# Rope squares added by GpSimd, norm sums of k and q side by side, and three stretches reordered, in an attention and mixture layer on eight cores

### What is the reference?

```python
def attn(hidden_states, ...):                    # x after a layer norm, T = 2048, 16 heads
    q = rmsnorm(hidden_states @ q_a_w, q_a_ln_w) @ q_b_w          # per head: 128 own + 64 rope
    kv_raw = hidden_states @ kv_a_w
    kv_latent = rmsnorm(kv_raw[..., :512], kv_a_ln_w)
    k_rope = kv_raw[..., 512:].reshape(B, T, 16, 64)
    kv = (kv_latent @ kv_b_w).reshape(B, T, 16, 256)              # k_nope, v
    k = jnp.concatenate([k_nope, k_rope], axis=-1)
    scores = jnp.einsum('bqhd,bkhd->bhqk', q, k) * scale          # causal
    return (softmax(scores) @ v) @ o_w
def ffn(h, Wr, U, V, attr, Wa):
    g = softmax(h @ Wr.T) * top2_mask; g = g / (g.sum() + 1e-8)
    out = einsum('bts,btsr,srh->bth', g, einsum('bth,shr->btsr', h, U), V)
    return out * (0.9 + 0.2 * (g @ sigmoid(attr @ Wa[0])))
x = x + attn(layernorm(x)); x = x + ffn(layernorm(x))
```

### What does the change do?

In words. A rope square is now 64 rows high, goes to a buffer of its own, and GpSimd adds it into the own square of the same part; the norm sum reads the result, four products for k and four for q, with `nk` directly ahead of `nq`. k's and q's squares have buffers apart. In the first head `qr` and `qn` stand ahead of `v`, and the step table gives the first step more of the next head's work. In the opening the x tiles 4 to 7 are loaded behind weight tiles 5, 6, 7 and 9 (before: 2, 4, 6 and 8). At the end the router of the last rows is split so that the small steps that release TensorE come ahead of output additions, and the last two rows of tiles are stored in two and three pieces (before: one and four).

```diff
-TR_AT = ((5, 7, 9, 10), (4, 6, 8, 10), (), ())
-LN_AT = ((0, 5, 7, 9), (0, 2, 4, 6), (0, 2, 4, 6), ())
+X_BEHIND = (5, 6, 7, 9)
+TR_AT = ((6, 7, 9, 10), (4, 6, 8, 10), (), ())
+LN_AT = ((4, 6, 8, 9), (0, 2, 4, 6), (0, 2, 4, 6), ())
...
     if h == 0:
-        order = kn + v[:1] + qr + nk + qn + v[1:2] + nq + v[2:]
+        order = kn + qr + qn + v[:2] + norms + v[2:]
     elif h == NH - 1:
-        order = qn + kn[:2] + nq + kn[2:] + v[:1] + nk + v[1:]
+        order = qn + kn + v[:1] + norms + v[1:]
     elif qr:
-        order = qr[:1] + kn + qr[1:] + nk + qn + v[:1] + nq + v[1:]
+        order = qr[:1] + kn + qr[1:] + qn + v[:1] + norms + v[1:]
...
+        if h == 0:
+            goal = max(goal, own[0] + FIRST_FILL)
         while todo and (spent + done < goal or n == LAST_FILL):
             num, kind, whose, part, size, ns = todo[0]
+            if kind == "nk" and table[n] or todo[0][1] == "v" and table[n] and table[n][-1][1] == "nq":
+                break
...
             for w in range(14):
                 pool_load_wab(e, w)
-                if w in (2, 4, 6, 8):
-                    c = 3 + w // 2
+                if w in X_BEHIND:
+                    c = 4 + X_BEHIND.index(w)
                     wait_h(e, c - 4)
                     load_xa(e, c)
...
                         e.tensor_tensor(dg, dg, B(O_KEEP, 128), ALU.mult).then_inc(
                             S["mask_rdy"], 1)
+                    for _, kind, whose, part, _, end, size in FILL[h][n]:
+                        if end == size and kind in ("kn", "qn"):
+                            pool_add_squares(e, whose, kind, part)
...
+        def pool_add_squares(e, h, kind, part):
+
+            u = sq_count(h, kind, part)
+            r0, r1 = 64 * (h % 2), 64 * (h % 2) + 64
+            e.wait_ge(S["sq_rdy"], 2 * u + 2)
+            own = B(sq_at(kind, part), 512, r0, r1)
+            e.drain()
+            e.tensor_tensor(own, own, B(A_RSQ + 512 * (u % 2), 512, r0, r1), ALU.add).then_inc(
+                S["sa_rdy"], 1)
+            e.drain()
...
-                    e.wait_ge(S["sq_rdy"], sq_done(whose, kind))
+                    e.wait_ge(S["sa_rdy"], 8 * (whose + 1))
...
-                    rope, t = divmod(k, 4)
-                    ones = O_OH + 32 * b if rope and kind == "nq" else O_ONES
-                    m = e.matmul(PB(bank, 0, 512, 32 * t, 32 * t + 32), B(ones, 32),
-                                 B(A_SQ + 2048 * rope + 512 * t, 512), start=(rope == 0),
-                                 stop=(rope == 1), skip_group_check=True)
+                    m = e.matmul(PB(bank, 0, 512, 32 * k, 32 * k + 32), B(O_ONES, 32),
+                                 B(sq_at(kind, k), 512), start=True, stop=True,
+                                 skip_group_check=True)
...
-            dve_q_sum(e, 47)
             for num, (kind, whose, part, _, _) in enumerate(GROUPS[0]):
                 dve_proj(e, num, kind, whose, part)
+                if num == 0:
+                    dve_q_sum(e, 47)
+                if kind == "qr":
+                    dve_k_squares(e, whose, part)
...
             dve_router(e, i - 1)
+            dve_router_max(e, i)
             dve_out(e, i - 2, 3)
-            dve_router(e, i)
-            e.drain()
-            for c in (i - 1, i):
-                for g in range(4):
-                    dve_out(e, c, g)
+            dve_router_z(e, i)
+            for g in range(4):
+                dve_out(e, i - 1, g)
+            dve_router_gate(e, i)
+            e.drain()
+            for g in range(4):
+                dve_out(e, i, g)
...
+        def dve_squares(e, h, kind, part, own, rope):
+
+            u = sq_count(h, kind, part)
+            r0, r1 = 64 * (h % 2), 64 * (h % 2) + 64
+            if part == 0 and h >= 1:
+                e.wait_ge(S["pj_pe"], place(h - 1, "nq") + 1)
+            a = B(own + 512 * part, 512)
+            e.tensor_tensor(B(sq_at(kind, part), 512), a, a, ALU.mult).then_inc(S["sq_rdy"], 1)
+            if u >= 2:
+                e.wait_ge(S["sa_rdy"], u - 1)
+            a = B(rope + 512 * part, 512, r0, r1)
+            e.tensor_tensor(B(A_RSQ + 512 * (u % 2), 512, r0, r1), a, a, ALU.mult).then_inc(
+                S["sq_rdy"], 1)
```

More of the change, by code:

```diff
@@ L30 @@
 O_ONES = 256
-O_OH = 384
 O_ATTRB = 448
@@ L64 @@
 A_OW = 75008
+A_RSQ = 103680
 NP = 6
@@ L112 @@
         "wq0", "wq1", "wr0", "wr1", "wkv0", "wkv1", "kr_in0", "kr_in1",
-        "pj_pe", "pj_ev", "sq_rdy", "bp_rdy", "bl_act", "bs_act",
+        "pj_pe", "pj_ev", "sq_rdy", "sa_rdy", "bp_rdy", "bl_act", "bs_act",
         "bias_rdy", "s_pe", "exp_act", "mask_rdy", "pv_pe", "at_ev", "at_st0",
@@ L162, in proj_groups @@
     v = [("v", h, t) for t in range(4)]
-    nk, nq = [("nk", h, 0)], [("nq", h, 0)]
+    norms = [("nk", h, 0), ("nq", h, 0)]
     if h == 0:
-        order = kn + v[:1] + qr + nk + qn + v[1:2] + nq + v[2:]
+        order = kn + qr + qn + v[:2] + norms + v[2:]
     elif h == NH - 1:
-        order = qn + kn[:2] + nq + kn[2:] + v[:1] + nk + v[1:]
+        order = qn + kn + v[:1] + norms + v[1:]
     elif qr:
-        order = qr[:1] + kn + qr[1:] + nk + qn + v[:1] + nq + v[1:]
+        order = qr[:1] + kn + qr[1:] + qn + v[:1] + norms + v[1:]
     else:
-        order = kn + qn[:1] + nk + qn[1:] + v[:1] + nq + v[1:]
-    size = {"kn": (4, 216), "qn": (12, 216), "qr": (12, 216), "v": (16, 57), "nk": (8, 110),
-            "nq": (8, 110)}
+        order = kn + qn + v[:1] + norms + v[1:]
+    size = {"kn": (4, 216), "qn": (12, 216), "qr": (12, 216), "v": (16, 57), "nk": (4, 150),
+            "nq": (4, 150)}
     return [(kind, at, t, *size[kind]) for kind, at, t in order]
@@ L179, with sq_count @@
 LAST_FILL = 38
+FIRST_FILL = 2000
 def place(h, kind):
     return G_BASE[h] + max(n for n, g in enumerate(GROUPS[h]) if g[0] == kind)
-def sq_done(h, kind):
-    first = "nq" if h == NH - 1 else "nk"
-    return 14 * h + (14 if kind != first else 8 if first == "nq" else 6)
+def sq_count(h, kind, part):
+    own = [g[:3] for g in GROUPS[h] if g[0] in ("kn", "qn")]
+    return 8 * h + own.index((kind, h, part))
 def fill_table(h):
@@ L225 @@
 O_FIRST, O_LAST = 2, NS
+LAST_PIECES = (((0, 2), (2, 4)), ((0, 2), (2, 3), (3, 4)))
 def first_out_table():
@@ L413, in sync_program @@
                     c = i - 2
-                    if c < NTC - 1:
+                    if c < NTC - 2:
                         e.wait_ge(S["out_ev"], 4 * (c + 1))
@@ L418, in sync_program @@
                     else:
-                        for g in range(4):
-                            e.wait_ge(S["out_ev"], 4 * c + g + 1)
-                            e.dma_start(out[128 * c:128 * (c + 1), 512 * g:512 * g + 512],
-                                        XRG(c, g)).then_inc(S[f"out_st{c % NX}"], 16)
+                        for a, b in LAST_PIECES[c - (NTC - 2)]:
+                            e.wait_ge(S["out_ev"], 4 * c + b)
+                            e.dma_start(out[128 * c:128 * (c + 1), 512 * a:512 * b],
+                                        XR(c)[:, 512 * a:512 * b]).then_inc(
+                                            S[f"out_st{c % NX}"], 16)
                 if i + NA < NTC:
@@ L432, in sync_program @@
             for b in range(NX):
-                n = len(range(b, NTC, NX)) + (3 if (NTC - 1) % NX == b else 0)
+                n = len(range(b, NTC, NX)) + sum(len(LAST_PIECES[c - (NTC - 2)]) - 1
+                                                 for c in (NTC - 2, NTC - 1) if c % NX == b)
                 e.wait_ge(S[f"out_st{b}"], 16 * n)
@@ L510, in gpsimd_program @@
             e.memset(B(A_KR[1], 2048, 0, 64), 0.0).then_inc(S["set_rdy"], 1)
+            for _, (kind, whose, part, _, _) in enumerate(GROUPS[0]):
+                if kind in ("kn", "qn"):
+                    pool_add_squares(e, whose, kind, part)
             e.wait_ge(S["qs_pe"], 4)
@@ L539, in gpsimd_program, with sq_at @@
                                         va[:, 2048 * q:2048 * q + 2048]).then_inc(S["wv"], 16)
+        def pool_add_squares(e, h, kind, part):
[7 more added lines that the diff above has]
+            e.drain()
+        def sq_at(kind, part):
+            return A_SQ + 512 * part + (2048 if kind in ("qn", "nq") else 0)
         def pool_load_wab(e, w):
@@ L581, in tensor_program @@
                 pe_proj(e, num, kind, whose, part, 0, size, size)
-                if num == 4:
+                if num == 3:
                     for g in range(4):
@@ L938, in vector_program @@
             e.memset(B(O_ONES, 128), 1.0)
-            e.memset(B(O_OH, 64), 0.0)
-            e.drain()
-            e.memset(B(O_OH, 32, 0, 64), 1.0)
-            e.memset(B(O_OH + 32, 32, 64, 128), 1.0)
             for c in range(4):
@@ L955, in vector_program @@
                 for b in range(4):
-                    if b == 0 and warm or b == 2 and g in (1, 2):
+                    if b in (0, 2) and g in (1, 2):
                         dve_stats(e, c + b // 2)
```

(36 more changed lines are left out.)

### What does the profiler show before the change?

The page is one execution under the profiler, slowest core; times in us unless marked ns, Lnnn a source line. Parts: engine busy times, 40 slices in busy tenths (PEclk is TensorE's granted clock), DMA queues, the critical chain, the costliest instruction groups (busy, mean ns, idle before and its releaser), DMA issues.

```text
span 1477.6 us, 28346 instructions; the slowest of 8 cores (1475.4 to 1477.6 us)
## 1 busy us (share of the span) xinstructions
PE 1439.4 (97%) x9697; PEld 762.6 (52%) x9697; DVE 701.1 (47%) x1442; ACT 520.4 (35%) x916; POOL 168.0 (11%) x358
## 2 busy tenths in 40 slices
PE   4899999999999999999999999999999999999997
PEld 2454444444455655556656566565655444444443
DVE  4555313333444444454444544445342555555555
ACT  3233221111145555555555555555566000000001
POOL 3000000000211111211112111121122000000000
PEclk9999999999999999999999999999999999999999
DMA  9964561000782102121021220211269676667523
GB/s 224 208 179 150 105 113 29 1 0 1 114 147 51 37 16 44 37 51 37 16 45 37 49 37 10 51 37 37 37 138 175 135 178 150 152 144 179 135 79 100
DMA packets 141095, 128.13 MB, mean 87 GB/s; under 512 B 117920, under 2 KB 122144, under 8 KB 134944
## 3 DMA queue, kind: packets, MB, share of 16 engines
q1 hardware_dynamic: 127472, 83.19, 22.5%
q0 software_dynamic: 13488, 43.14, 17.6%
HBM read 115.70 MB, written 29.36 MB: 98 GB/s over the span
## 4 chain that ended last, share of the span: by engine, by line
PE 94%; DMA 4%; DVE 1%; issue 0%; ACT 0%; DVEq 0%; POOL 0%; SPq 0%; ACTq 0%; POOLq 0%
PE PS L632 21%; PE PS L823 17%; PE PS L760 14%; PE PS L869 9%; PE PS L845 8%; PE PS L847 8%; PE PS L699 4%; PE PS L817 4%; PE PS L812 4%; PE PS L790 4%; DMA AB<-wab 3%; PE PS L828 1%; PE PS L746 1%; DMA AB<-x 1%; PE PS L615 0%
## 5 line engine op out<-in xcount | busy, mean ns | idle before, releaser
L1291 ACT ACTIVATE AB<-PS,AF 128x512 bf16<-128x512 f32 (+3 forms) x640 | 398.0, 625 | 327.8 <-PE PS L847 310.9
L632 PE MATMUL PS<-AB 128*128 128x512 bf16 x1536 | 339.1, 383 | 4.9 <-DMA AB<-wab 4.0
L823 PE MATMUL PS<-AB 128*128 128x512 bf16 x1152 | 311.6, 379 | 0.6 <-DVE AB L1118 0.6
L632 PEld LDWEIGHTS PS<-AB 128*128 128x128 bf16 x1536 | 150.8, 99 | 188.5 <-issue 13.0
L869 PEld LDWEIGHTS PS<-AB 128*128 128x128 bf16 x2176 | 167.0, 98 | 127.6 <-issue 18.1
L869 PE MATMUL PS<-AB 128*128 128x129 bf16 x2176 | 228.1, 220 | 0.0
L845 PE MATMUL PS<-AB 128*128 128x512 bf16 (+3 forms) x640 | 222.0, 347 | 1.4 <-ACT AB L1291 1.3
L847 PE MATMUL PS<-AB 128*128 128x512 bf16 (+3 forms) x640 | 222.0, 347 | 0.0
L760 PE MATMUL PS<-AB 128*128 128x512 bf16 x960 | 216.0, 379 | 0.0
L1118 DVE TENSOR_TENSOR AB<-PS,AB 128x512 bf16<-128x512 f32 x96 | 66.4, 692 | 257.5 <-PE PS L823 257.5
L526 POOL TENSOR_TENSOR AB<-AB 128x128 bf16<-128x128 bf16 x256 | 113.5, 449 | 581.5 <-ACT AB L1291 581.0
(11 more groups left out here) (107 smaller groups left out, 1047.3 us busy)
## 6 DMA issues: line engine op xcount, KB each, us to landing
AB<-x SPq DMA_DIRECT2D x28, 1024.0 KB, 8.6
out<-AB SPq DMA_DIRECT2D x15, 1024.0 KB, 5.8
AB<-wab POOLq DMA_DIRECT2D x24, 512.0 KB, 13.0
AB<-ow POOLq DMA_DIRECT2D x16, 512.0 KB, 22.8
attn_spill<-AB SPq DMA_DIRECT2D x64, 128.0 KB, 2.1
AB<-qbn POOLq DMA_DIRECT2D x16, 384.0 KB, 9.7
AB<-x POOLq DMA_DIRECT2D x4, 1024.0 KB, 26.0
AB<-kvb POOLq DMA_DIRECT2D x16, 256.0 KB, 7.6
```

The costliest lines, as they stand in the source:

```text
L632: m = e.matmul(PB(n % NBA), B(s + 128 * k, 128), B(HT(g, k), 512), start=(k == 0), stop=(k == 15), skip_group_check=True)
L823: m = e.matmul(PB(bank), B(w + 128 * k, 128), QLAT(part, k), start=(k == 0), stop=(k == size - 1), skip_group_check=True)
L1291: e.activation(B(A_P + 512 * (st % NP) + o, w), PB(st % 2, o, w), ACT.Exp, bias=F(F_NB + h % 2, 1), scale=SCALE).then_inc(S["exp_act"], 1)
```

### How fast was the old version?

| what | us |
|---|---|
| median of 3 runs | 1483.6 (1478.55 to 1624.79) |
| the profiled execution | 1479.19, span 1477.6 |
| TensorE busy | 1439.4 (97%) |
| VectorE busy | 701.1 (47%) |
| ScalarE busy | 520.4 (35%) |
| GpSimd busy | 168.0 (11%) |

### What happened to the run time?

Run time went up by 10.2%.

The changed kernel takes 1632.2 us against 1481.1 us: 1.102 times the time of before, 95% interval 1.1005 to 1.1036.

A forecast was written before the change was run, and what follows sets the result against it. The prediction took TensorE, busy for 1439.4 of 1477.6 us, as the bound. Its terms, -9.9 - 3.5 - 2 + 6 = -9.4 us, from a fast level of 1479 to 1484 us, gave 1472 us, range 1463 to 1482.

The forecast's parts named there:

- TensorE is the bound, only its work and waits count: Whole kernel: TensorE is busy for 1439.4 of 1477.6 us and makes 94% of the chain of waits.
- Each add takes 1.25 us: GpSimd, eight 64x512 adds for each head: estimated 1.25 us each, 10 us of a head's 46, off TensorE's path by itself.
- The rival way to a slower kernel: Adds of 2.5 us make two or three masks a head 2 us late: about 1528 us; slower by over 2% given 0.05.
- Masks behind adds cost 0.5 us a head, 6 us in all: Diagonal masks queue behind GpSimd's adds: 0.5 us stall in about 14 heads, plus the first head's norms, 6 us given back.
- 9.9 us less for the norm sums: TensorE's norm sums: one group of eight products kept for each head, 16 × 0.62 = 9.9 us less.
- 3.5 us back in the opening: Opening: a weight tile is awaited 4.0 us; one x load moved behind it gives about 3.5 us back.
- 2 us at the end and in the first head: Waits of 1.4 us for the router's products at the end and 2.3 us for first-head copies: 2 us removed.

### Why was the prediction wrong?

The forecast was 1472 us, 0.6% faster. The measured time is 1632.2 us, 10% slower (1630.3 us as the mean of three runs from 1626.6 to 1634.3; the numbers here start from that one and from 1481.3 us for the kernel before). The main cause is GpSimd's queue, whose work starts in the order in which it was issued: adds of the rope squares stand ahead of masks that TensorE needs, and drains around each add wait for weight loads of the same queue. With counters in place of the drains the kernel took 1575.9 us; with the adds also put behind each run of diagonal masks 1488.8 us; with no adds at all 1473.1 us. So of the 149 us over the kernel before, taken away in this order, 54.4 are the drains', 87.1 the order's and 15.7 what the adds still cost, and 8.2 us come back from the rest of the change.

- **TensorE is the bound, only its work and waits count.** Right. Outside attention the times moved by 0.6 us ahead of it and by -3.4 us at the end; all of the loss is TensorE standing, or running at a lower clock.
- **Each add takes 1.25 us.** Right: 1.15 to 1.17 us, beside loads or not. The rival way to a slower kernel, adds of 2.5 us that make two or three masks a head late, 1528 us in all, had the late masks right and their cause wrong: the adds were as fast as estimated, and where they stood made the loss. The Trainium skill, GPSIMD Engine Reference, section 4.1 Engine selection, advises VectorE for elementwise work and puts a two-input operation on GpSimd at about twice the time; here a square of the same 64x512 takes VectorE 0.42 us alone and the add takes GpSimd 1.15 us, so the trace shows a larger ratio, 2.7.
- **Masks behind adds cost 0.5 us a head, 6 us in all.** This step failed. (Its own terms, 0.5 us in 14 heads and a little more, already give over 7 us.) It took the fourth k part alone and counted the add as 1.3 us of delay for one mask. In fact the adds of the second and third k parts already stand ahead of the first mask of the run, and GpSimd also waits there for VectorE's copy and two squares of the third: in the thirteenth head the exp ended at 1103.37 us and the mask started at 1107.35 us. The same comes back at the next add and at the second q part. In thirteen heads in a row TensorE waited 56.0 us for masks, 4.3 us a head with up to 3.8 us at once, and 5.2 us for the norm sums, 0.4 us a head. With the drains gone, moving the adds behind the masks took the waits for masks from 63.2 to 2.6 us and 87.1 us off the time.
- **No term for the clock.** After a 2.14 us stall in the thirteenth head the granted clock was 0.52 for 3.5 us, the lower of the two levels, and 1.00 again behind that. Three heads in a row of the kernel before had 1.00 throughout. A head's mean was 0.97, so its busy time rose too, to about 49 us where the kernel before had 46.5. The Trainium skill, TensorE: Matmul & The Clock Gate, Part 1, says that the throttled clock is the default state and activity releases it; the trace agrees, 0.52 behind the stall. The order of GpSimd's queue thus cost more than the stalls seen in the waits: 87.1 us of time against 60.6 us of waits for masks, 6.2 us a head (53.0 against 46.8 us). That the rest is the clock's is argued and not shown by a run of its own; the granted clock was 0.97 with the adds ahead of the masks and 1.00 with them behind.
- **The drains were left out of the sum.** This was the second failure. The change puts two around every add, in a queue that also loads weights. They held GpSimd 39.2 us in the first head, 4.7 and about 14.5 us behind later loads, and about 1 us behind the loads of the third head, each time until those loads had landed. Waits on counters in their place took 54.4 us off. In the kernel before, one drain with no add raised the time from 1481.3 to 1499.3 us, which shows it alone.
- **9.9 us less for the norm sums.** Right in kind, too large: without adds k's and q's eight products together last 0.86 us and not 0.61 to 0.62. TensorE's busy time for them fell from 19.7 to 12.8 us there, and to 11.7 us in the changed kernel; a head without adds is 0.35 us shorter, which over 15 heads is 5.2 us.
- **3.5 us back in the opening.** Failed. In the changed kernel's trace the wait for a weight tile was 0.6 us where it had been 4.0, but waits for copies of turned tiles (2.7 us) and for VectorE's sum (1.7 us) came in its place, and the first score started 0.6 us later. Nor does the fall hold from kernel to kernel: three more with the new opening waited 3.1, 3.4 and 4.7 us for weight tiles, and the old opening, in the kernel with one drain added, 2.5 us for them and 2.7 us for the copies.
- **2 us at the end and in the first head.** Too small, and not where it was put: the end alone gave 3.4 us, and the wait for copies in the first head's projection stayed (2.1 us after 2.3).

### What carries over to other kernels?

Before work is given to an engine that is 11% busy, list what stands behind it in its queue: an in-order queue passes on the new work's time and also the new work's own wait to every later consumer. Place it behind the urgent short operations; here that placement was worth 87 us with the same 128 adds. On GpSimd, order the engine's own operations by counters, not by drains, where its queue also issues loads; here that was worth 54 us.

### What did the runs show of the hardware?

- A drain of GpSimd did not end until the loads issued from its queue had landed: 39.2 us behind fourteen output weight tiles in the changed kernel (last landing at 459.9 us, end of the drain at 460.7), 24.3 us in the kernel before with one drain added (440.2 and 442.4 us). With waits on GpSimd's own counters instead, the add went on at 422.9 us under a DMA busy share of 1.00.
- A stall of TensorE of 2.14 us in the thirteenth head was followed by 3.5 us at a granted clock of 0.52. Such a stall does not always do this: with counters in place of the drains, one of 2.18 us in the first head, which ended at 417.8 us, was followed by a granted clock of 1.00 from 417.7 to 425 us.
- VectorE was slower beside GpSimd's adds: its 128 squares of 128x512 took 525 ns on average in the changed kernel and 425 ns in the kernel without adds.
- Eight 32-column products, four each for k's and q's norm sums, took 0.86 us with nothing to wait for (0.62 to 0.77 us behind short waits in the changed kernel); eight that add up in pairs for one of the two took 0.61 us. Why was not tried.
